# ScalarE's order of unloads and decay exponentials in the odd slots before slot 14, and the place of the weight-scale sum

**Profiler page.** The page is one execution under the profiler, slowest core; times in us unless marked ns, Lnnn a source line. Parts: engine busy times, 40 slices in busy tenths (PEclk is TensorE's granted clock), DMA queues, the critical chain, the costliest instruction groups (busy, mean ns, idle before and its releaser), DMA issues.

```text
span 1674.0 us, 30816 instructions; the slowest of 8 cores (1656.9 to 1674.0 us)
## 1 busy us (share of the span) xinstructions
PE 1492.0 (89%) x9526; PEld 798.9 (48%) x9526; DVE 1272.6 (76%) x2091; ACT 1277.4 (76%) x2066; POOL 231.8 (14%) x281
## 2 busy tenths in 40 slices
PE   2678889989989998646999999999999999999995
PEld 1445556656655665412444444444444444444442
DVE  3577787777888887646788887878787878787754
ACT  3677778787988887617788888888888888787861
POOL 0122222222222222200001010100001010101000
PEclk9989999999999999768999999999999999999997
DMA  8888998988899889994243434333434343443333
GB/s 268 280 241 274 260 284 286 291 282 262 271 309 295 274 272 286 237 241 130 57 90 82 93 80 92 82 89 82 89 82 89 82 89 82 89 86 94 68 66 73
DMA packets 245299, 283.71 MB, mean 169 GB/s; under 512 B 178192, under 2 KB 195216, under 8 KB 240656
## 3 DMA queue, kind: packets, MB, share of 16 engines
q1 hardware_dynamic: 238272, 243.97, 52.8%
q0 software_dynamic: 6864, 37.76, 8.3%
HBM read 200.93 MB, written 42.47 MB: 145 GB/s over the span
## 4 chain that ended last, share of the span: by engine, by line
PE 55%; DVE 14%; ACT 10%; DMA 9%; issue 7%; SPq 3%; POOL 1%; DVEq 1%; ACTq 0%; POOLq 0%
PE F2b L857 13%; PE F1b L842 13%; PE F2a L857 13%; PE F1a L842 12%; ACT s_E L1379 4%; SPq L431 2%; DMA s_E<-lts 2%; DMA lts<-s_ltp 2%; DVE s_ksm L932 2%; DVE s_ssq L930 1%; DVE s_Ab L983 1%; ACT s_wst L1334 1%; PE KO L657 1%; DVE s_wqo L1034 1%; PE QBa L672 1%
## 5 line engine op out<-in xcount | busy, mean ns | idle before, releaser
L842 PE MATMUL F1a<-s_w1r,s_qxfm 128*128 128x512 fp8e4 x1024 | 233.5, 382 | 16.6 <-DMA s_qxfm<-s_xu 15.1
L857 PE MATMUL F2a<-s_w2r,s_qhfm 128*128 128x512 fp8e4 x1024 | 235.8, 385 | 9.4 <-DMA s_qhfm<-s_uh 9.4
L842 PE MATMUL F1b<-s_w1r,s_qxfm 128*128 128x512 fp8e4 x1024 | 233.0, 381 | 5.5 <-ACT F1b L1511 5.5
L857 PE MATMUL F2b<-s_w2r,s_qhfm 128*128 128x512 fp8e4 x1024 | 233.3, 382 | 4.6 <-DMA s_qhfm<-s_uh 4.6
L842 PEld LDWEIGHTS F1a<-s_w1r,s_qxfm 128*128 128x128 bf16 x1024 | 100.3, 98 | 139.9 <-issue 20.8
L857 PEld LDWEIGHTS F2a<-s_w2r,s_qhfm 128*128 128x128 bf16 x1024 | 101.1, 99 | 134.2 <-issue 16.5
L1379 ACT ACTIVATE s_E<-s_E,s_ebias 128x128 f32<-128x128 f32 x512 | 154.4, 388 | 14.1 <-POOL s_E L569 14.1
L842 PEld LDWEIGHTS F1b<-s_w1r,s_qxfm 128*128 128x128 bf16 x1024 | 100.3, 98 | 128.2 <-issue 8.9
L857 PEld LDWEIGHTS F2b<-s_w2r,s_qhfm 128*128 128x128 bf16 x1024 | 100.5, 98 | 127.5 <-issue 8.3
L1551 ACT ACTIVATE s_uh<-s_gel,s_mmagic 128x1024 bf16<-128x1024 f16 x128 | 144.9, 1134 | 19.4 <-DVE s_gel L1114 19.2
L1536 ACT ACTIVATE s_gel<-F1a,s_c1col 128x1024 f16<-128x1024 f32 x64 | 71.2, 1113 | 103.6 <-PE F1a L842 103.6
(11 more groups left out here) (173 smaller groups left out, 2671.3 us busy)
## 6 DMA issues: line engine op xcount, KB each, us to landing
s_E<-lts POOLq DMA_DIRECT2D x32, 1024.0 KB, 10.8
s_wst<-w1T SPq DMA_DIRECT2D x64, 512.0 KB, 10.4
s_wst<-w2T SPq DMA_DIRECT2D x64, 512.0 KB, 9.0
s_xin<-x SPq DMA_DIRECT2D x32, 512.0 KB, 10.1
s_Pb<-pts SPq DMA_DIRECT2D x64, 256.0 KB, 10.3
s_xres<-x SPq DMA_DIRECT2D x32, 512.0 KB, 11.6
x2s<-s_xres SPq DMA_DIRECT2D x32, 512.0 KB, 9.5
s_xq<-x2s SPq DMA_DIRECT2D x32, 512.0 KB, 4.1
```

The source lines that it names most:

```text
L842: i = e.matmul(out, qxfm[c % 2][:, kc * 128:(kc + 1) * 128], w1r[:, lo:lo + 512], start=False, stop=(kc == 7), skip_group_check=True)
L857: i = e.matmul(F2[d % 2][:, eh * 512:(eh + 1) * 512], qhfm[:, kc * 128:(kc + 1) * 128], w2r[:, kc * D + eh * 512:kc * D + (eh + 1) * 512], ...
```

**Timings so far.**

- time, median of 3 runs: 1671.73 us
- profiled execution: its own time: 1675.53 us
- its span (slowest core, core 2; cores 1656.9 to 1674.0 us): 1674.0 us
- busy in the span: TensorE / VectorE / ScalarE / GpSimd: 1492.0 / 1272.6 / 1277.4 / 231.8 us
- from 130 to 380 us (250 us): TensorE / VectorE / ScalarE busy: 216.8 / 194.6 / 202.5 us
- the same stretch: granted clock, DMA share: 0.97, 0.90

**Reference program.**

```python
# x: (16, 2048, 1024), 16 heads of 64, hidden width 4096
h = layernorm(x)
q, k, v = h @ Wq.T, h @ Wk.T, h @ Wv.T              # per head of 64
k = k / max(norm(k), 1e-12)
k_bar = k.mean(-1)
gamma = sigmoid(W_gamma * k_bar + b_gamma)
lam = sigmoid(W_lambda * k_bar + b_lambda)
rho = (1 - lam) * gamma
# along the tokens:  S = rho * S + (1 - rho) * outer(v, k);  y = q @ S
x = x + layernorm(y @ Wo.T)
# BitLinear feed-forward: activations scaled to +-127 per token and rounded,
# weights to -1, 0, 1 with ONE scale per matrix:
scale = 1.0 / clip(mean(abs(w)), 1e-5)
wq = clip(round(w * scale), -1, 1) / scale
x = x + layernorm(bitlinear(layernorm(gelu(bitlinear(layernorm(x), w1, b1))), w2, b2))
```

**Change tried.** Two things. In ScalarE's odd slots 1 to 13 the 16 exponentials of the next slot's decay tile are put behind the unloads of K, Y, the state and Q/V, directly ahead of the gates' norm; slots from 14 on and the even slots keep their order. And the sum of the weights' scale over the partitions (a matmul with ones) goes from the end of slot 13, into columns 0 and 1 of `DS`, to slot 14, ahead of the gate sums, into columns 448 and 449; VectorE takes the scale from there behind the gate bias of slot 14, and TensorE waits for that only ahead of the state update of slot 14, which overwrites these columns.

```diff
--- before.py
+++ after.py
@@ -680,7 +680,8 @@
             if p >= 2:
                 e.wait_ge(sf_done, 2 * (p - 1))
             if p == 8:
-                e.wait_ge(th_ready, 1)
+                e.wait_ge(wsum_ready, 1)
+                e.matmul(DS[:, 448:450], ones[:], wsum[:], start=True, stop=True).then_inc(ws_full, 1)
             e.matmul(DS[:, 0:32], tri[:], lr[:], start=True, stop=True)
             e.matmul(DS[0:32, 64:64 + CH], lr[:], tri[:], start=True, stop=True).then_inc(gl_full, 1)
 
@@ -720,6 +721,8 @@
             if c:
                 e.wait_ge(sf_done, c)
             e.wait_ge(bias_ready, min(NP, c // 2 + 2))
+            if c == Q0:
+                e.wait_ge(th_ready, 1)
             for h in range(H):
                 hp, pc = h % 2, h // 2
                 lo = (c % 2) * D + h * 64
@@ -823,10 +826,6 @@
             o_proj(c)
             if c == NTT - 1:
                 open_pair(1)
-            if c == 13:
-                e.wait_ge(wsum_ready, 1)
-                e.wait_ge(sf_done, c + 1)
-                e.matmul(DS[:, 0:2], ones[:], wsum[:], start=True, stop=True).then_inc(ws_full, 1)
 
         def ffn1(c, j):
             n = 4 * c + j
@@ -1213,6 +1212,12 @@
                 decay_scores(c, 1)
             if gating:
                 gate_bias(p + 1)
+            if c == Q0:
+                e.wait_ge(ws_full, 1)
+                step(e.tensor_scalar(iswcol[:], DS[:, 448:450], 1.0 / (D * HID), 1e-5, ALU.mult,
+                                     ALU.max))
+                L.settle()
+                L.done(e.reciprocal(swcol[:], iswcol[:]), th_ready)
             if c < NTT:
                 scale_q(c)
                 shrink_state(c)
@@ -1246,10 +1251,6 @@
                 L.settle()
                 step(e.tensor_reduce(wsum[:, 0:1], absacc[:, 0:32], AX.X, ALU.add))
                 L.done(e.tensor_reduce(wsum[:, 1:2], absacc[:, 32:64], AX.X, ALU.add), wsum_ready)
-                e.wait_ge(ws_full, 1)
-                step(e.tensor_scalar(iswcol[:], DS[:, 0:2], 1.0 / (D * HID), 1e-5, ALU.mult, ALU.max))
-                L.settle()
-                L.done(e.reciprocal(swcol[:], iswcol[:]), th_ready)
             if c == NTT - 2:
 
                 e.wait_ge(rows_in, 2 * 16)
@@ -1459,12 +1460,13 @@
                 unload_qv(p + 1, 4 * i)
             if c < NTT and not last:
                 unload_qv(p + 1, 4 * i + 1)
-            if i == 1 and c + 1 < NTT:
+            late = i == 1 and c < Q0
+            if i == 1 and not late and c + 1 < NTT:
                 decay(c + 1, 0)
             if c == 0:
                 for n in range(28, 32):
                     cast_centred(n)
-            if c + 1 < NTT:
+            if c + 1 < NTT and not late:
                 decay(c + 1, 1)
             if c + 4 < NTT:
                 unload_k(c + 4)
@@ -1478,6 +1480,9 @@
                     cast_state(c)
                 if not last:
                     unload_qv(p + 1, 4 * i + 3)
+            if late:
+                decay(c + 1, 0)
+                decay(c + 1, 1)
             if c == Q0:
                 e.wait_ge(th_ready, 1)
             if i == 1 and c + 4 < NTT:
```

**Predicted.** No engine is full in slots 1 to 13; the chain through the gates was taken to bound the kernel. 1671.7 + 24 - 10.5 - 4.5 = 1681 us, range 1664 to 1692 us.

**After the run.** The kernel now needs 1.5% more time.

The kernel after takes 1697.09 us (median), before 1671.73 us: 25.4 us slower, a ratio of 1.0148 (95% interval 1.0135 to 1.0161). The forecast was slower, 1681 us, with a range to 1692 us; the loss is more than two and a half times the one forecast, and the time lies above the range.

What follows compares the result with a forecast made beforehand.

Steps and rivals of the forecast that it cites:

- The gate logarithm: In odd slot 11, with ScalarE idling for K, the logarithm was to start at about 337.8, 3.5 us later.
- The delay: Slots 1 to 13: the chain through the gates ends last, so the next slot's gate sums start as much later.
- Seven odd slots: Odd slots 1 to 13: the later logarithm, 3.5 us, was to add 24 us in all, unabsorbed by even slots.
- The waits for the mask: Exponentials' waits in odd slots, 10.5 us in all: ScalarE was to work meanwhile, taking 10.5 us off the loss.
- The moved sum: Around slot 14: removes TensorE's 5.46 us stop and most of ScalarE's 4.79 us wait; taken as 4.5 us saved.
- The slots after that: Slots behind slot 14: unchanged, they were to pass the difference on, adding nothing.

**Why the prediction was wrong in size.**

The prediction had the direction and the source of the delay, and missed its size. The main cause of the loss is ScalarE's new order in the odd slots: alone, with the sum of the weights' scale left where it was, it makes the kernel 24 us slower than before (ratio 1.0149), the whole of the loss. It works in two ways. ScalarE stands 3.3 to 3.5 us for K's projection, which the exponentials used to cover. And the gate functions come after the exponentials, so VectorE stands 4.8 us for the norm, TensorE stops 2.7 us for the gates in the next slot, and K's projection behind that runs largely at the lower clock.

Point by point:

- The gate logarithm was to come 3.5 us later in each odd slot, since the exponentials no longer overlap K's projection and VectorE waits for the norm. That is right in slot 11: measured from the slot's start it came 3.75 us later (17.26 us after it, before 13.51).
- The delay was to reach the pair of slots by way of this logarithm, the chain through the gates being what ends last. That is only half right. With the gate functions put ahead of the late exponentials the logarithm came 12.3 us after the slot's start, sooner than before, and the commonest pairs still took 41.4 and 42.4 us. ScalarE's own idle time of 3.2 us for K is enough for that part. Both ways give about 3.5 us, so the size came out right whichever it was, by luck.
- Seven odd slots were to cost 3.5 us each, 24 us. This is the step that failed. A pair costs 4.9 us more: 44.3 us against 39.35 us on a core that hardly waited for the mask, and slot 1 costs about 5 us (from the norm before it to its own, 48.8 us before and 54.0 us after in the median of the cores). That is 6 x 4.9 + 5, some 34.5 us in place of 24. The prediction carried the delay as far as TensorE's gate sums, and put at nothing what a stop does to TensorE's clock. TensorE now stops 2.7 us for the gates and then, as before, 1.8 us for the scores' decay products, and is granted 0.56 to 0.67 of its clock in what follows; K's projection of the even slots takes 5.1 to 6.5 us in place of 3.4 to 3.6. Before, this befell 18 of 48 even slots, after all 48. With both stops filled by needless matmuls, and the gates as late as ever, K's projection was back at 3.4 to 3.6 us and the pair at 42.2 us instead of 44.4, 2.2 us less. In the kernel before the low clock cost 1.7 us where it came (pairs of 40.0 to 40.4 us against 38.3 to 38.7), and on the core with pairs of 39.35 us it came in three slots of six. So there 3.75 + 2.2, less half of 1.7, gives 5.1 us a pair, where 4.9 were measured.
- The waits for the mask, 10.5 us, were to be saved. That is right for that execution's slowest core: after, no core waits for the mask in slots 2 to 13, and from slot 1 to 13 the slowest core of the kernel after takes 19 us more than this core of before, but 29.5 us more than a core of before that hardly waited. But this sum varies from core to core (0.2 to 14.8 us) and with it the time before. The profiled execution of before lay 3.8 us above its median, so the median execution had probably less to save; no run here shows it.
- The moved sum was to give 4.5 us. The pair from slot 13 to 15 is 4.4 us shorter in the kernel after, but against the new order alone it is 2.6 us shorter. Moved alone, with ScalarE's order of before, the sum shortens that pair by 1.7 us in the median of the cores and the time by 3.9 us, with an interval from 0.3 to 7.4. A part of the 4.4 us comes with the order: alone it took that pair from 44.8 to 43.0. TensorE's stop did not go away as the prediction said: it is 6.97 us in the kernel after, because the gate sums stand behind the sum and the last tile is late.
- The slots after that were to pass the difference on. Right: the pairs from slot 15 on take 37.3 to 39.9 us in both.

In the profiled executions the terms add up to +34.5 - 10.5 - 4.4 = 19.6 us, and the spans differ by 19.7 us. That it fits to 0.1 us is partly luck: between the two slowest cores slot 1's norm lay 7.3 us apart, not 5, and 2.2 us came back behind slot 15. Of the 25.4 us between the medians the other 5.6 are the distances of the two profiled executions from their medians.

What the loss consists of was taken apart in three runs. With both of TensorE's stops filled the ratio to before was 1.0080. With the gate functions put ahead of the late exponentials instead it was 1.0082, down from 1.0149, and the pairs went from 44.4 to about 42 us. The two gains are alike, so nearly all that the late gates cost is the low clock behind the stops that they bring. With half of the exponentials put back ahead of K as well the ratio fell to 0.9996. By those ratios the late gates with the clock behind them make 11 us, and ScalarE's idle time for K 14 us, each to within some 4 us. The second is a net sum: the waits for the mask came back with it (13.4 us on the slowest core).

**What to carry to other kernels.**

Before an engine's long operation is moved behind a wait, look at what it covers: these exponentials filled 3.3 us in which K was not there, every time, while the wait that moving them removes came in three of six pairs on the slowest core. Carry a delay through every engine that it reaches, TensorE too, and look at the granted clock and at the matmuls' durations behind each of its stops: there two stops of 2.7 and 1.8 us cost another 2 us. And a wait that varies between cores and executions is no fixed sum to be saved.

**What the runs showed of the hardware.**

Short stops of TensorE are enough for the lower clock. In the kernel after, the stretch behind one stop of 2.7 us was granted 0.56. With that stop filled by needless matmuls, one of 3.27 us a little later did the same to the next projection (5.75 us in place of 3.6). With needless matmuls in both, 0.4, 0.7 and 1.0 us were left of the stops, and the clock stayed at 1.00. Between them it isn't regular. In the kernel before, with stops of 2.05 and 0.79 us in slot 10 K's projection was granted 0.68, with 1.84 and 0.79 us in slot 12 it was granted 1.00. The stops, and the granted clock of the two stretches, on K's bank alone:

```profile
301.27 0.40 PE L703 MATMUL AY<-s_QV 64*128 64x128 bf16 x8 [2.05 <-DVE s_Ab L983]
302.46 5.30 PE L657 MATMUL KO<-s_wk,s_xnT 128*128 128x512 bf16 x16 [0.79 <-DVE s_xres L905]
...
341.42 0.40 PE L703 MATMUL AY<-s_QV 64*128 64x128 bf16 x8 [1.84 <-DVE s_Ab L983]
342.61 3.61 PE L657 MATMUL KO<-s_wk,s_xnT 128*128 128x512 bf16 x16 [0.79 <-DVE s_xres L905]
...
302.40:307.80 5.40, 5.30 (x16) 1.89 (x16) 0.00 (x0) 0.00 (x0) 0.68 0.98 351
342.60:346.20 3.60, 3.59 (x16) 1.47 (x16) 0.00 (x0) 0.00 (x0) 1.00 0.92 287
```

The 20 needless matmuls of 0.12 us in the first stop alone cost nothing that could be seen: the ratio was 1.0139, that of the kernel after 1.0148. They stand in time in which TensorE had to wait. What the 24 more in the second stop cost by themselves is not measured apart from what the clock gave back.
